# Maxima from the split halves instead of the pair stack, with float32 products behind them, in a fused cross-attention and FFN kernel

### Which function is being tuned?

```python
# x 32x100x256, ctx 32x361x256; 16 heads of 16; the mask is all zeros in the given inputs
def attention(q, k, v, mask, wo_w, wo_b):            # heads split off the last axis
    scores = einsum('bhqd,bhkd->bhqk', q, k) + mask   # no scale in front of the softmax
    ctx = einsum('bhqk,bhkd->bhqd', softmax(scores), v)
    return relu(merge(ctx) @ wo_w.T + wo_b)

def fp4(x):                                           # blocks of 16 on the last axis
    scale = maximum(max(abs(xb)) / 6.0, 1e-12)
    return GRID[searchsorted(MID, abs(xb / scale))] * sign(xb) * scale
    # GRID = 0, 0.5, 1, 1.5, 2, 3, 4, 6

def ffn(x, w_gate, w_up, w_down):
    h = silu(fp4(x) @ fp4(w_gate).T) * (fp4(x) @ fp4(w_up).T)     # 704 wide
    return fp4(h) @ fp4(w_down).T

x = x + attention(layernorm(x), ctx, ctx, mask, wo_w, wo_b)
x = x + ffn(layernorm(x), w_gate, w_up, w_down)
```

### Which lines change?

The maxima of every batch come from the high halves alone: `turn_high` turns a copy of the queries in which the other head of each pair is zero, and `max_scores` multiplies 32 rows of it with `k_hi`. In front of that product stand, in batches 0 and 1, one or two products of the same queries and keys over all 128 rows into the same bank, which the last product overwrites. `warm` has 36 products of zeros ahead of everything. VectorE adds the mask and takes the maximum in one instruction. The query stack is built by TensorE (`turn_stack`) instead of DMAs; the key stack still goes by DRAM, and holds 4 batches instead of 3. Sums are inverted after `turn_att` has put the queries on partitions, and the result is turned back. The bias is a product of its own. FFN weights and activations are one float32 tensor each and its products plain float32. VectorE does both rounding steps of the weights. The first loads are in another order, and the order of the pieces on every engine is new.

```diff
-                    if b:
-                        last = nc.tensor.matmul(dst, query_stack[0:SPLIT_ROWS, b % STACKS, a, c, :], key_stack[0:SPLIT_ROWS, b % STACKS, a, :],
-                                                start=True, stop=not masked)
-                    else:
...
-                        last = nc.tensor.matmul(dst, q_hi[0][rows, half, c, :], k_hi[0][rows, half, :], start=True, stop=not masked)
+            def max_scores(b, h, fill=0):
+                n = H * b + h
+                k, j, c = h // (2 * JS), h // 2 % JS, h % 2
+                if h == 0:
+                    pe.wait_ge(s["k_high"], b + 1)
+                    pe.wait_ge(s["high_copied"], b + 1)
+                if n >= MAX_BANKS:
+                    pe.wait_ge(s["max_read"], n - MAX_BANKS + 1)
+                dst = psum[0:S, MAXB + n % MAX_BANKS, 0:L]
+                for _ in range(fill):
+                    nc.tensor.matmul(dst, q_high_t[b % 2][:, 2 * k + c, :], k_hi[b][:, k, :], start=True, stop=True)
+                rows = slice(PAIR * j, PAIR * (j + 1))
+                nc.tensor.matmul(dst, q_high_t[b % 2][rows, 2 * k + c, :], k_hi[b][rows, k, :], start=True, stop=True).then_inc(s["max_ready"], 1)

+            def warm(n):
+                pe.wait_ge(s["blanked"], 1)
+                for _ in range(n):
+                    nc.tensor.matmul(psum[:, SCORE, 0:256], blank[:, 0:P], blank[:, 0:256], start=True, stop=True)

             def read_max(b, h):
-                nc.vector.tensor_reduce(neg_max[b % 2][:, h:h + 1], psum[0:S, MAXB + (H * b + h) % MAX_BANKS, 0:L], AX.X, ALU.max,
-                                        negate=True).then_inc(s["max_read"], 1)
+                nc.vector.tensor_tensor_reduce(sifted[i][:, :], psum[0:S, MAXB + i, 0:L], mask_t[:, b, :], 1.0, LOWEST,
+                                               ALU.add, ALU.max, maxima_of[b][:, h:h + 1]).then_inc(s["max_read"], 1)

+            def turn_stack(b, half):
...
+                for n in range(PAIRS):
+                    last = nc.tensor.transpose(stack_turn[:, n * S:(n + 1) * S], queries[b % 2][:, PAIRS * half + n, :], ident16[0:S, 0:S])

             def gate_up(u):
...
-                    split_product(dst[u % len(SETS)], lambda l, k: x_t[b % slots["x"]][l][:, k, :], lambda r, k: wgu[r][:, k, cols],
-                                  range(HALVES)).then_inc(s[done], 1)
+                    for k in range(HALVES):
+                        last = nc.tensor.matmul(dst[u % len(SETS)], x_t[b % slots["x"]][:, k, :], wgu[:, k, cols], start=(k == 0), stop=(k == HALVES - 1))

             def project(b, after):
...
-                for g in range(GS):
-                    last = nc.tensor.matmul(proj_bank, att[b][:, g, :], wo_t[:, g, :], start=(g == 0), stop=(g == GS - 1))
+                nc.tensor.matmul(proj_bank, ones[0:1, :], bias[:, :], start=True, stop=False)
+                for k in range(HALVES):
+                    last = nc.tensor.matmul(proj_bank, att_t[b % 2][:, k, :], wo_t[:, k, :], start=False, stop=(k == HALVES - 1))

 # the order of the DMA queue (the first part)
-            load_x()
-            load_mask()
-            load_weight(0)
-            stack_ones()
-            load_keys(0)
-            load_keys(1)
-            load_weight(1)
+            load_x()
+            load_keys(0)
+            load_mask()
+            load_x_rest()
+            load_keys(1)
+            load_mask_rest()
+            stack_ones()
+            load_values(0)
+            load_keys(2)
+            spill_keys(0, 0)
+            load_keys(3)
+            load_values(1)
+            spill_keys(0, 1)
+            load_projection()
+            load_bias()
+            load_values(2)
+            load_weight(0)
+            load_values(3)
+            load_weight(1)
+            load_weight(2)
+            spill_keys(1, 0)
+            stack_keys(0, 0)

 # the order on TensorE, where the first scores stand
-                for h in range(2, 6):
-                    max_scores(1, h)
-                for n in range(0, 2):
-                    scores(0, n)
...
+                max_scores(1, 15, 1)
+                for h in range(0, 4):
+                    max_scores(2, h)
+                for n in range(0, 2):
+                    scores(0, n)
```

More of the change, by code:

```diff
@@ L33 @@
 KT = len(KEYS)
-UNITS = JS * KT
+UNITS = GS * KT
 VW = DH + 1
@@ L66, with xattn_ffn @@
 MAX_BANKS = 3
-def xattn_ffn(nc, x, keys_t, values, mask, wo_t_in, w_gate, w_up, w_down, key_rows, query_rows, out):
+def xattn_ffn(nc, x, keys_t, values, mask, wo_t_in, bias_in, w_gate, w_up, w_down, key_rows, out):
     stack = ExitStack()
@@ new lines, in deviation @@
+            def deviation(b, moment, sums, rstd, name):
+                pool.wait_ge(s[f"{name}_moments"], b + 1)
+                if b == 0 and name == "q":
+                    pool.wait_ge(s["set_half"], 1)
+                    pool.wait_ge(s["set_eps"], 1)
+                nc.gpsimd.tensor_tensor(sums[:, b:b + 1], moment[:, b, 1:2], eps[:, :], ALU.add).then_inc(s[f"{name}_eps"], 1)
+                pool.wait_ge(s[f"{name}_eps"], b + 1)
+                nc.gpsimd.tensor_tensor(rstd[:, b:b + 1], sums[:, b:b + 1], neg_half[:, :], ALU.pow).then_inc(s[f"{name}_rstd"], 1)
@@ L567, in w_copy @@
                 act.wait_ge(s["w_turned"], TURN0[i] + n + 1)
-                nc.scalar.copy(dst, turn_bank(rows, sum(c for _, c in srcs))).then_inc(s["w_copied"], 1)
+                nc.scalar.copy(dst, psum[0:rows, TURN, 0:sum(c for _, c in srcs)]).then_inc(s["w_copied"], 1)
             def magic(k, b):
@@ L618, in _ @@
-            for n in range(4, 6):
+                nc.scalar.copy(h_t[u % slots["h"]][:, :, :].rearrange("p k t -> p (k t)"), h_turn).then_inc(s["h_copied"], 1)
+            constants()
+            negative_identity()
+            high_keys(0)
+            high_pairs(0)
+            high_queries(0)
+            normalize_queries(0)
+            copy_high(0)
+            high_pairs(1)
+            high_queries(1)
+            normalize_queries(1)
+            copy_high(1)
+            high_keys(1)
@@ L619, in _ @@
+            copy_stack(0, 0)
+            sum_mask()
+            copy_stack(0, 1)
+            high_queries(2)
+            normalize_queries(2)
+            copy_stack(1, 0)
+            high_keys(2)
+            normalize_queries(3)
+            high_pairs(2)
+            copy_stack(1, 1)
+            high_queries(3)
+            copy_high(2)
+            high_keys(3)
+            high_pairs(3)
+            w_magic(0)
+            copy_high(3)
+            for n in range(0, 8):
                 exponentials(0, n)
@@ L647, in _ @@
-            turned_max(2)
-            normalize_x(0)
-            exponentials(2, 0)
+            w_magic(2)
+            for n in range(0, 5):
+                exponentials(1, n)
+            copy_out(0)
+            for n in range(5, 10):
+                exponentials(1, n)
+            center_x(0)
+            copy_stack(3, 0)
+            exponentials(1, 10)
+            w_copy(0, 3)
+            copy_stack(3, 1)
+            exponentials(1, 11)
+            magic("x", 0)
+            w_copy(1, 0)
@@ L665, in _ @@
[L665 to L673 removed]
+            copy_out(1)
+            for n in range(4, 9):
+                exponentials(2, n)
+            center_x(1)
+            for n in range(9, 11):
+                exponentials(2, n)
+            copy_x(0)
+            exponentials(2, 11)
@@ L880, in _ @@
             query_moments(3)
-            q_shifts()
+            for h in range(0, 10):
+                read_max(0, h)
             flag_mask()
+            for h in range(10, 16):
+                read_max(0, h)
+            for h in range(0, 2):
+                read_max(1, h)
+            clamp_max(0)
+            for h in range(2, 5):
+                read_max(1, h)
             w_maxima(0)
-            low_queries(0)
+            for h in range(5, 7):
+                read_max(1, h)
             w_invert(0)
-            for h in range(0, 2):
-                read_max(0, h)
@@ L925, in _ @@
             for h in range(0, 3):
                 read_max(3, h)
+            w_round(1)
+            read_max(3, 3)
+            reciprocal_sums(0)
+            read_max(3, 4)
+            normalize_att(0)
+            read_max(3, 5)
+            w_grid(1)
+            for h in range(6, 9):
+                read_max(3, h)
+            middle(0)
+            for h in range(9, 11):
+                read_max(3, h)
             maxima("x", 0)
-            take_scales("x", 0)
+            for h in range(11, 13):
+                read_max(3, h)
@@ L970, in _ @@
+            grid_of("h", 0)
+            value_h(1)
+            maxima("h", 1)
             invert("h", 1)
-            round_of("h", 0)
+            reciprocal_sums(3)
             value_h(2)
-            grid_of("h", 0)
-            middle(3)
-            maxima("h", 2)
-            low_x(2)
-            f_shifts(3)
-            round_of("h", 1)
```

(233 more changed lines are left out.)

1192 lines of the change are left out of this document (477 added, 715 removed).

### Where does the old version spend its time?

One profiled execution on the slowest core, in us unless ns is written; L12 is line 12 of the kernel. 1 busy time (PEld: TensorE's weight loads), 2 busy tenths in 40 slices (PEclk: granted clock), 3 DMA queues, 4 the chain that ended last, 5 costly groups with the idle time before them and its releaser, 6 DMA issues.

```text
span 142.0 us, 2766 instructions; the slowest of 8 cores (134.7 to 142.0 us)
## 1 busy us (share of the span) xinstructions
PE 102.6 (72%) x1021; PEld 77.7 (55%) x1021; DVE 95.5 (67%) x208; ACT 73.0 (51%) x145; POOL 70.8 (50%) x85
## 2 busy tenths in 40 slices
PE   0002367500797279999999799999998997798992
PEld 0001122100354248778777377677997887797781
DVE  2516689950697016573649998818899989999921
ACT  3046349294085034554434889795683456644310
POOL 3032972993049980009408301200977868999500
PEclk9999999999999999999999999999999999999999
DMA  2999687889268992348103000000000000000110
GB/s 67 260 317 332 206 245 175 185 188 197 78 153 126 192 239 85 136 125 162 24 0 123 0 5 0 1 5 0 5 2 5 0 0 5 0 5 7 30 49 29
DMA packets 11999, 13.35 MB, mean 94 GB/s; under 512 B 4104, under 2 KB 10448, under 8 KB 11984
## 3 DMA queue, kind: packets, MB, share of 16 engines
q1 hardware_dynamic: 11984, 13.14, 37.2%
HBM read 10.40 MB, written 2.71 MB: 92 GB/s over the span
## 4 chain that ended last, share of the span: by engine, by line
PE 33%; DMA 24%; DVE 16%; issue 8%; SPq 6%; POOL 5%; ACT 5%; ACTq 0%; POOLq 0%
DMA key_stack<-key_rows 10%; DMA key_t<-in_keys_t 7%; PE psum L1136 6%; PE psum L1230 5%; PE psum L1128 5%; PE psum L1199 5%; DMA query_rows<-q_lo 4%; DMA key_rows<-k_lo 4%; PE psum L1076 3%; DVE w_raw L808 3%; PE psum L1105 3%; DVE w_g L814 3%; SPq L249 2%; PE psum L1084 2%; DVE neg_max L759 2%
## 5 line engine op out<-in xcount | busy, mean ns | idle before, releaser
L759 DVE TENSOR_REDUCE neg_max<-psum 100x1 f32<-100x361 f32 x64 | 30.5, 521 | 19.6 <-PE psum L1199 18.0
L546 ACT ACTIVATE probs<-psum 128x400 f32<-128x400 f32 (+1 forms) x48 | 22.7, 505 | 17.5 <-PE psum L1230 17.1
L1199 PE MATMUL psum<-key_stack,query_stack 96*100 96x361 f16 x48 | 19.6, 457 | 10.5 <-DMA key_stack<-key_rows 9.7
L1230 PE MATMUL psum<-query_stack,key_stack 97*128 97x200 f16 (+1 forms) x96 | 18.1, 301 | 0.9 <-ACT probs L546 0.4
L418 POOL TENSOR_TENSOR w_part_hi<-w_g,w_top 128x1536 fp32r<-128x1536 f32 (+1 forms) x3 | 8.2, 2738 | 18.6 <-DVE w_g L802 18.6
L1199 PEld LDWEIGHTS psum<-key_stack,query_stack 96*100 96x100 f16 x48 | 7.5, 166 | 15.0 <-DMA key_stack<-key_rows 10.4
L1128 PE MATMUL psum<-probs,val_ones 128*17 128x100 f32 (+1 forms) x384 | 12.5, 280 | 3.5 <-issue 3.5
L1230 PEld LDWEIGHTS psum<-query_stack,key_stack 97*128 97x128 f16 (+1 forms) x96 | 10.7, 130 | 6.2 <-issue 2.1
L1128 PEld LDWEIGHTS psum<-probs,val_ones 128*17 128x17 f32 (+1 forms) x384 | 9.3, 108 | 5.4 <-issue 4.4
L1204 PE MATMUL psum<-k_hi,q_hi 32*100 32x361 f16 x16 | 7.1, 527 | 6.3 <-issue 4.5
L1136 PE MATMUL psum<-wgu_hi,x_hi 128*100 128x352 f32 x32 | 10.9, 340 | 0.0
(11 more groups left out here) (106 smaller groups left out, 263.2 us busy)
## 6 DMA issues: line engine op xcount, KB each, us to landing
key_stack<-key_rows SPq DMA_DIRECT2D x12, 180.5 KB, 5.1
val_ones<-in_values SPq DMA_DIRECT2D x4, 408.0 KB, 5.7
key_t<-in_keys_t SPq DMA_DIRECT2D x4, 361.0 KB, 9.5
query_stack<-query_rows SPq DMA_DIRECT2D x12, 100.0 KB, 4.0
w_raw<-in_w_gate SPq DMA_DIRECT2D x1, 768.0 KB, 9.6
w_raw<-in_w_up SPq DMA_DIRECT2D x1, 768.0 KB, 11.3
key_rows<-k_hi SPq DMA_DIRECT2D x4, 180.5 KB, 5.2
key_rows<-k_lo SPq DMA_DIRECT2D x4, 180.5 KB, 5.8
```

Of the source, the lines that this page charges most:

```text
L546: nc.scalar.activation(probs[kt][0:rows, j, :, :].rearrange("p g q -> p (g q)"), psum[0:rows, SCORE + n % 2, 0:GS * S], ACT.Exp).then_inc( ...
L759: nc.vector.tensor_reduce(neg_max[b % 2][:, h:h + 1], psum[0:S, MAXB + (H * b + h) % MAX_BANKS, 0:L], AX.X, ALU.max, negate=True).then_inc ...
L1199: last = nc.tensor.matmul(dst, query_stack[0:SPLIT_ROWS, b % STACKS, a, c, :], key_stack[0:SPLIT_ROWS, b % STACKS, a, :], start=True, stop ...
L1230: last = nc.tensor.matmul(dst, key_stack[0:used, b % STACKS, a, n0:n0 + rows], query_stack[0:used, b % STACKS, a, :, :].rearrange("p c q - ...
```

### How fast was the old version?

| | |
|---|---|
| median of 3 runs | 145.03 us (143.76 to 146.86) |
| span of the profiled execution, slowest core | 142.0 us (134.7 to 142.0 over the cores) |
| TensorE busy | 102.6 us, 72% |
| VectorE busy | 95.5 us, 67% |
| ScalarE busy | 73.0 us, 51% |
| GpSimd busy | 70.8 us, 50% |
| moved by DMA | 13.35 MB, mean 94 GB/s |
| granted TensorE clock, slowest core | 1.000 (0.915 to 1.000 over the cores) |
| TensorE busy in 24 to 36 us, 60 to 72 us | 2.77 us, 12.00 us |

### Did it help?

The kernel now needs 17.9% more time.

The changed kernel takes 171.65 us (median of 5 runs, 169.44 to 172.38) against 145.91 us for the kernel before (143.76 to 148.73): ratio 1.1785, 95% interval 1.1593 to 1.1976. It is 18% slower, where 130 us was forecast. A ratio compares only the faster ones of the executions of both kernels, so it can differ a little from the quotient of the medians.

What follows compares the result with a forecast made beforehand. The prediction took the kernel before to be waiting for data, DMA into key_stack holding up TensorE and VectorE. 145 - 13 (earlier gapless TensorE) - 2 (lighter tail), remaining TensorE work even, gave 130 us, between 120 and 141.

Steps and rivals of the forecast that it cites:

- I expect maxima to run from about 10 us at VectorE's pace: Start: maxima need no stack; at 0.52 us each, the 36 ahead of the first scores end near 30 to 35 us.
- 13 us won: First scores: first stack lands at 35 to 40 us, TensorE gapless from about 40 us instead of 53 us.
- The pace near 54 us: Kernel before: TensorE's scores were said to resume at full pace only near 54 us.
- The fused maximum at 0.52 us: VectorE's fused add and maximum, not in the trace; taken as 0.52 us from rows of 521, 488 and 686 ns.
- I call it even: Remaining TensorE work: float32 loses 3.6 and 1 us; some 8 us saved, against 3 us stack turns and nine score units.
- Float32 products, 2.4 us for 8 passes over 352 columns: Plain float32 replacing split products: 0.45 us more for each of 8 parts, 3.6 us lost, and 1 us in down product.
- 2 us less: Tail: lighter VectorE and GpSimd work was to take 2 us off.
- The way to a slower kernel: Fused maximum 0.69 us and more, stacks landing near 55 us, dearer float32: 148 us; slower by over 2% had chance 0.08.

Runs made afterwards that it cites:

- the kernel with the late dense stretch: Changed kernel without the 48 products in front of the maxima, plus 36 products of zeros over 128 rows just ahead of the first scores: 154.8 us, ratio 1.0723.

### Why was the prediction wrong?

**The cause.** The changed kernel is 25.7 us slower (171.65 against 145.91 us) because its maxima come from products over 32 rows that stand among products over 97 and 128 rows, and because 48 products over 128 rows were put in front of 32 of them. Two edits take the whole loss back. Without the 48 products the kernel took 158.95 us, 12.7 us less. With the maxima's own products over all 128 rows as well it took 143.81 us, 15.1 us less again, level with the kernel before (144.12 us beside it); the maxima are then other numbers, so this is a measurement and not a ready replacement. The other way round, the kernel before took 154.81 instead of 144.12 us when only its maxima were cut from 96 rows to 32.

**How it costs.** Behind a 32-row product between taller ones the next product starts 0.47 us later instead of 0.30 us, and the two score products that follow take 0.45 instead of 0.34 us, both at half clock. The weights show where the time goes: with 128 rows for the maxima they were loaded 0.17 to 0.30 us ahead of their product, across a change to or from 32 rows only as the product itself started. In batch 0 this and the two products in front made a maximum cost 0.77 + 0.47 = 1.24 us of TensorE, while VectorE needs half a microsecond; VectorE's idle time ahead of its maxima was 30.3 us with the 48 products and 17.5 us without them. The page "TensorEngine Tiling" of the Trainium skill says in its section "Key Properties" that changing the tiling mode, not just the tile, drains TensorE. The traces agree in so far as no weights are loaded ahead across the change and the next start comes 0.47 - 0.30 = 0.17 us late; they do not name a tiling mode. At full clock, the kernel with the late dense stretch shows starts 0.28 us apart behind a 32-row product, the kernel with 128 rows 0.15 to 0.17 us, so the cost stays there too.

How dear the 48 products are depends on the clock. One core of the changed kernel kept the full clock to about 31 us, a maximum there cost 0.72 us (starts at 20.83 and 21.55 us), and its first scores came at 42.7 us instead of 52.7 to 54.2 us on the others. With zeros in the 48 products one core did the same, with its first scores at 42.5 us. So of the 15.0 us by which the first scores of the slowest core were late, some 11 us are by this comparison the price of half clock on the same work, and some 3.5 us that of the work itself.

**What it does to the clock.** On the slowest core the full clock of TensorE came at 114 us in the changed kernel and at about 72 us in the kernel before; with 128 rows for the maxima it came at 47 us on core 1 and stayed to the FFN. In the changed kernel the busy column was full from 24 to 48 us and the clock stayed at 0.50. The page "TensorE: Matmul & The Clock Gate" of the Trainium skill says in its Part 1 that the default state is throttled and that activity releases the throttle; the 36 dense products ahead of the first scores agree, since the clock was at 1.00 in the window behind them. With fewer rows the full clock came later (in the kernel before, the products of probabilities and values first ran at full clock at 76 to 81 us over the cores with 32 rows for the maxima, at 54 to 74 us with 96); whether that is for the stalls or for the smaller number of rows multiplied is not shown. How much of the 15.1 us is the direct stall and how much the later clock no run separates: the 28 maxima of that stage stand in 19 groups among taller products, and 0.28 us for each group (0.17 + 0.11) is an estimate of 5 us of stalls, which would leave about 10 us for the clock. The clock of one core is not steady either: five of the eight cores of the kernel before fell back to half clock between 72 and 90 us, and one of the kernel with 128 rows fell to 0.52 in 72 to 84 us.

**Step by step.**

- "I expect maxima to run from about 10 us at VectorE's pace", first scores at 40 us: wrong for this kernel. The forecast left out the 48 products in front, which the change shows plainly; the first scores came at 54.2 us. Without those products they came at 39.8 us: loads, stacks and VectorE were ready by then.
- "from about 40 us TensorE works without a gap, where before it did from 53 us: 13 us won": mis-sized. In the kernel before the first scores started at 39.2 us already, and TensorE was idle for 5.1 us in all between 36 and 60 us, so there were not 13 us to win there. The pace near 54 us, which the forecast calls full, was half: two score products took 0.33 us, and 0.17 us from 73 us on.
- The fused maximum at 0.52 us: right. It measured 528 ns, against 521 ns for the plain one.
- "What is left for TensorE is about as much ... I call it even": this step failed too. It counted products and not their neighbours. The stage from the first scores to the FFN took 69.9 us instead of 60.3, and still 68.3 us without the products in front.
- Float32 products, 2.4 us for 8 passes over 352 columns: right, 2.37 us. The stage from the first FFN product to the end grew by 1.0 us, where the forecast had 2 us less.
- The way to a slower kernel, dear fused maxima and late stacks: wrong in both halves. The loss came by a way that the forecast did not name.
- The clock is not in the forecast at all. The clock column of the kernel before read 1.00, though TensorE ran at half clock to about 72 us; the prices were read at 97 to 102 us, at full clock, while most of the stage from the first scores to the FFN ran at half in the changed kernel (54.2 to 114 us).

That real queries and keys are multiplied instead of zeros in the 48 products changes nothing: with zeros the ratio to the kernel before was 1.1817, with real operands 1.1785.

### What carries over to other kernels?

Keep the number of rows alike among products that alternate on TensorE: a product over fewer rows than its neighbours can cost more than one over all of them (32 rows instead of 96 made the kernel before 10.7 us slower), and the price shows in the distance between starts, not in the durations. Products added to keep the engine busy must be priced at the clock that is granted where they stand, and against the engine that waits for what follows. Check a clock column against two durations of the same instruction before believing that it reads full speed.

### What did the runs show of the hardware beyond this?

- The granted clock in the record reads 1.00 until its first change. The kernel without the 48 products and without the 36 products of zeros has 1.00 in 48 to 60 us and starts 0.47 us apart, as at a recorded 0.50. Mean clocks of kernels whose first change comes at different times (0.975 on one core there, 0.718 on the same core with the 36 products, at 158.09 and 158.95 us) cannot be compared.
- A product over 32 rows behind one of its like is not dear: in the kernel before with 32 rows for the maxima, two in a row took 0.77 us of TensorE from 53.18 us to the next product at 53.95 us, at half clock, where 0.47 us for each would make 0.94 us. The change of height is what costs.
- With the maxima over 128 rows, seven cores ended at 134.4 to 136.0 us and one at 141.7 us, with the clock at 0.52 in 72 to 84 us on that one and 1.00 on core 1. Where the time is that of the slowest core, one fall of the clock on one core can set it. In the changed kernel it went the other way: one core of eight, at full clock to about 31 us, was done 10 us and more before the rest.
